# Softmax scaling moved from VectorE to ScalarE, the factor 100 folded into the tower's weights, another layout of the transposed weights, and 16 warm-up matmuls instead of 40

**Profiler page.** The page is one execution under the profiler, slowest core; times in us unless marked ns, Lnnn a source line. Parts: engine busy times, 40 slices in busy tenths (PEclk is TensorE's granted clock), DMA queues, the critical chain, the costliest instruction groups (busy, mean ns, idle before and its releaser), DMA issues.

```text
span 1252.4 us, 22399 instructions
## 1 busy us (share of the span) xinstructions
PE 1224.8 (98%) x9156; PEld 916.1 (73%) x9156; DVE 1110.7 (89%) x726; ACT 1010.8 (81%) x1062; POOL 448.9 (36%) x400
## 2 busy tenths in 40 slices
PE   7999999999999999999999999999999999999999
PEld 6677767777777776777777777777767777677766
DVE  4888899999999999899999999999999999999963
ACT  3788789887898888888888878888888888888762
POOL 7755432323433334332442332532332332331000
PEclk9999999999999999999999999999999999999999
DMA  3100000000000000000000000000000000000000
GB/s 97 26 18 16 14 16 12 18 13 14 18 15 15 18 14 16 18 14 14 18 16 13 18 17 11 20 16 12 18 15 12 19 18 12 16 18 10 1 1 1
DMA packets 10638, 20.79 MB, mean 17 GB/s; under 512 B 5029, under 2 KB 5802, under 8 KB 10538
## 3 DMA queue, kind: packets, MB, share of 16 engines
q0 software_dynamic: 8448, 17.32, 5.5%
q1 hardware_dynamic: 1946, 2.05, 0.6%
q10 hardware_dynamic: 144, 0.00, 0.0%
HBM read 19.34 MB, written 0.00 MB: 15 GB/s over the span
## 4 chain that ended last, share of the span: by engine, by line
PE 84%; DVE 11%; ACT 3%; issue 2%; DVEq 0%; POOL 0%; ACTq 0%; POOLq 0%
PE main_psum L602 21%; PE scores_psum L638 16%; PE main_psum L592 14%; PE main_psum L594 12%; PE main_psum L593 12%; DVE x L338 6%; PE main_psum L655 3%; DVE low L345 3%; PE main_psum L726 2%; PE main_psum L669 2%; ACT fm L468 1%; DVE normed_t L396 1%; ACT high L476 1%; PE main_psum L677 1%; DVE neg_max L370 0%
## 5 line engine op out<-in xcount | busy, mean ns | idle before, releaser
L468 ACT ACTIVATE fm<-main_psum,attn_bias 128x1056 f32<-128x1056 f32 x512 | 584.4, 1142 | 190.7 <-PE main_psum L594 185.6
L338 DVE TENSOR_TENSOR x<-fields 128x2112 f32<-128x2112 f32 (+1 forms) x257 | 602.1, 2346 | 78.5 <-PE main_psum L594 38.8
L242 POOL DMA_INDIRECT emb<-table,index x256 | 375.4, 1466 | 625.5 <-PE main_psum L655 564.5
L592 PE MATMUL main_psum<-high,attn_w_high 128*128 128x352 f32 x1016 | 409.3, 403 | 11.2 <-DVE low L345 10.6
L345 DVE TENSOR_TENSOR low<-x,high 128x1408 fp32r<-128x1408 f32 x254 | 400.7, 1619 | 3.9 <-ACT high L476 3.6
L602 PE MATMUL main_psum<-x,attn_w 128*128 128x352 f32 x1028 | 357.7, 470 | 9.3 <-ACT fm L468 7.5
L476 ACT ACTIVATE high<-x 128x1408 fp32r<-128x1408 f32 x254 | 348.4, 1372 | 4.6 <-DVE x L338 4.6
L594 PE MATMUL main_psum<-low,attn_w_high 128*128 128x352 f32 x1016 | 328.4, 323 | 0.0
L593 PE MATMUL main_psum<-high,attn_w_low 128*128 128x352 f32 x1016 | 327.5, 322 | 0.0
L592 PEld LDWEIGHTS main_psum<-high,attn_w_high 128*128 128x128 f32 x1016 | 191.1, 188 | 105.7 <-ACT fm L468 28.4
L638 PE MATMUL scores_psum<-fm,gnn_col 128*32 128x264 f32 x4096 | 254.4, 389 | 0.0
(11 more groups left out here) (60 smaller groups left out, 330.8 us busy)
## 6 DMA issues: line engine op xcount, KB each, us to landing
emb<-table,index POOLq DMA_INDIRECT x256, 2.9
w<-w_top SPq DMA_DIRECT2D x1, 768.0 KB, 4.5
gnn<-gnn_t SPq DMA_DIRECT2D x1, 512.0 KB, 3.5
w<-w_top SPq DMA_DIRECT2D x1, 512.0 KB, 5.4
weighted<-ids_cols SPq DMA_DIRECT2D x1, 132.0 KB, 2.3
last_emb<-table,index POOLq DMA_INDIRECT x8, 4.1
attn_w<-attn_w_t SPq DMA_DIRECT2D x1, 64.0 KB, 2.0
out<-result SPq DMA_DIRECT2D x4, 0.9 KB
```

Of the source, the lines that this page charges most:

```text
L242: nc.gpsimd.indirect_dma_start(out=emb[:, n % EMB_RING, v, :], out_offset=None, in_=table, in_offset=bass.IndirectOffsetOnAxis(ap=index[:, ...
L338: nc.vector.tensor_tensor(to.rearrange("p (g k i) -> p g k i", g=rows, k=SHIFTS), left, right, ALU.mult).then_inc(product_ready, 1)
L468: nc.scalar.activation(fm[:, s % FM_RING, HALF * part:HALF * (part + 1)].rearrange("p (c n) -> p c n", c=3), main_psum[:, at:at + 3, 0:CHU ...
L592: nc.tensor.matmul(to, attn_w_high[:, :], h, start=True, stop=False)
```

**Timings so far.**

| | before |
|---|---|
| median of 3 runs | 1256.19 us (1255.68 to 1256.33) |
| the profiled execution's own time | 1254.24 us |
| its span, first to last instruction | 1252.4 us |
| TensorE (PE) busy | 1224.8 us, 98% |
| VectorE (DVE) busy | 1110.7 us, 89% |
| ScalarE (ACT) busy | 1010.8 us, 81% |
| GpSimd (POOL) busy | 448.9 us, 36% |
| chain that ended last | PE 84%, DVE 11%, ACT 3%, issue 2% |
| mean granted TensorE clock | 1.000 |
| transpose to `normed_t` on VectorE (8 times), mean | 2.13 us |
| warm-up matmuls (80 records), start and end | 1.53 and 12.36 us |
| gathers of sets 0 and 3 issued | 5.28 and 9.02 us |
| first product of VectorE starts | 13.29 us |

**Task.**

```python
row, col = np.triu_indices(33, k=1)
inner = x[:, row] * x[:, col]                                   # 1024 x 528 x 128
fm = relu(einsum('bpd,ad->bpa', inner, attn_W) + attn_b)
scores = einsum('ba,bpa->bp', gnn_feature, fm)
attn = softmax(scores, axis=1)
attn_output = einsum('bp,bpd->bd', attn, inner) * 100.0
z = concatenate([gnn_feature, attn_output, gnn_feature], axis=1)
h = maximum(z @ W_top1 + b_top1, 0.0)                           # 384 -> 512
h = maximum(h @ W_top2 + b_top2, 0.0)                           # 512 -> 256
y = h @ W_top3
```

**Change tried.**

- The four multiplications of the softmax weights by one over their sum (`norm_parts`) are done by ScalarE: the first in the iteration with t = 0, the other three in that with t = 2, ahead of `make_high`; for the last tile they stand before the tower. VectorE keeps the reciprocal.
- The factor 100 is multiplied once into `w1[:, 1, :]`.
- `normed_t` is laid out field by field, so that the transpose writes contiguously, and the copies to `diag` read with a stride.
- 16 warm-up matmuls instead of 40.
- Of block 0, the wrapped columns and the last field of sets 1 to 3 are copied by ScalarE, where VectorE did it between the products.

```diff
-    WARM_UP = 40
+    WARM_UP = 16
-        normed_t = sb("normed_t", [P, TSETS, FIELDS])
+        normed_t = sb("normed_t", [P, FIELDS, TSETS])
...
@@ VectorE: block 0
-            def wrap_first(v):
-                to = fields[:, 0, GROUPS * v:GROUPS * (v + 1), :]
+            def wrap_first():
+                to = fields[:, 0, 0:GROUPS, :]
...
-                    dve.wait_ge(first_copied, v + 1)
-                    dve.wait_ge(first_wrapped, 2 * (v + 1))
+                    dve.wait_ge(first_copied, 1 + SIDE_COPIES * v)
+                    dve.wait_ge(first_wrapped, 2)
...
@@ VectorE: softmax
-            def softmax_norm(T):
+            def softmax_scale(T):
 
                 dve.wait_ge(exp_done, T + 1)
-                nc.vector.reciprocal(total[:, 1:2], total[:, 0:1]).then_inc(scale_step, 1)
-                dve.wait_ge(scale_step, 2 * T + 1)
-                nc.vector.tensor_scalar(total[:, 2:3], total[:, 1:2], 100.0, None, ALU.mult).then_inc(scale_step, 1)
-                dve.wait_ge(scale_step, 2 * T + 2)
-                wait(dve, weights_turned, T)
-                scale = total[:, 2:3]
-                low_rows = SHIFTS + 1
-                for to, source in (
-                        (normed[:, 0:low_rows, :], square[:, 0:low_rows, 0:KEPT]),
-                        (normed[:, low_rows:KEPT, SHIFTS:KEPT], square[:, low_rows:KEPT, SHIFTS:KEPT]),
-                        (normed[:, low_rows:FIELDS, 0:SHIFTS], square[:, low_rows:FIELDS, FIELDS:WRAPPED]),
-                        (normed[:, KEPT, SHIFTS:KEPT], square[:, SHIFTS:KEPT, KEPT])):
-                    nc.vector.tensor_scalar(to, source, scale, None, ALU.mult).then_inc(normed_ready, 1)
+                wait(dve, normed_ready, NORM_OPS * T)
+                nc.vector.reciprocal(total[:, 1:2], total[:, 0:1]).then_inc(scale_ready, 1)
...
-                nc.vector.transpose(normed_t[:, :, :].rearrange("p t i -> p i t"), normed[:, :, :]).then_inc(
-                    weights_turned, 1)
+                nc.vector.transpose(normed_t[:, :, :].rearrange("p i t -> p (i t)"),
+                                    normed[:, :, :].rearrange("p i j -> p (i j)")).then_inc(weights_turned, 1)
...
-            wrap_first(0)
+            wrap_first()
             product(0)
-            wrap_first(1)
             product(1)
-            wrap_first(2)
-            wrap_first(3)
...
                     nc.vector.tensor_tensor(w1[:, 0, :], w1[:, 0, :], w1[:, 2, :], ALU.add).then_inc(w1_summed, 1)
+                    nc.vector.tensor_scalar(w1[:, 1, :], w1[:, 1, :], 100.0, None, ALU.mult).then_inc(w1_summed, 1)
...
-                nc.vector.tensor_copy(diag[q, :, g, :], normed_t[q, :, :]).then_inc(last_diag_ready, 1)
+                nc.vector.tensor_copy(diag[q, :, g, :], normed_t[q, :, :].rearrange("p i t -> p t i")).then_inc(
+                    last_diag_ready, 1)
@@ ScalarE: block 0 (copy_first)
+                nc.scalar.activation(to[:, :, 0:KEPT], source, ACT.Copy).then_inc(first_copied, 1)
+                if v > 0:
+                    nc.scalar.activation(to[:, :, FIELDS:WRAPPED], source[:, :, 0:SHIFTS], ACT.Copy).then_inc(
+                        first_copied, 1)
+                    act.wait_ge(last_copied, 1)
+                    nc.scalar.activation(to[:, :, KEPT:FIELDS], last_t[:, 0, GROUPS * v:GROUPS * (v + 1)].rearrange(
+                        "p (g o) -> p g o", o=1), ACT.Copy).then_inc(first_copied, 1)
...
@@ ScalarE: fill_diag, normalize
-                nc.scalar.activation(diag[q, sets, g, :], normed_t[q, sets, :], ACT.Copy).then_inc(diag_ready, 1)
+                nc.scalar.activation(diag[q, sets, g, :], normed_t[q, :, sets].rearrange("p i t -> p t i"),
+                                     ACT.Copy).then_inc(diag_ready, 1)
...
+            def normalize(T, part):
+                act.wait_ge(scale_ready, T + 1)
+                wait(act, weights_turned, T)
+                to, source = norm_parts[part]
+                nc.scalar.activation(to, source, ACT.Copy, scale=total[:, 1:2]).then_inc(normed_ready, 1)
...
                 relu("A", e)
+                if t == 2 and T >= 1:
+                    for part in (1, 2, 3):
+                        normalize(T - 1, part)
                 if e + 2 < SETS:
                     make_high(e + 2)
...
                 relu("A", e + 1)
+                if t == 0 and T >= 1:
+                    normalize(T - 1, 0)
...
             exponentials(TILES - 1)
+            for part in range(NORM_OPS):
+                normalize(TILES - 1, part)
             act.wait_ge(tower_loaded, 80)
```

More of the change, by code:

```diff
@@ L89, in dlrm_tower_kernel @@
         neg_max = sb("neg_max", [P, 2])
-        total = sb("total", [P, 3])
+        total = sb("total", [P, 2])
         result = sb("result", [P, LANE])
@@ L136, in dlrm_tower_kernel @@
         exp_done = sem("exp_done")
-        scale_step = sem("scale_step")
+        scale_ready = sem("scale_ready")
         normed_ready = sem("normed_ready")
@@ L150, in dlrm_tower_kernel @@
         NORM_OPS = 4
+        square = weights[:, 0:FIELDS * WRAPPED].rearrange("p (i j) -> p i j", j=WRAPPED)
+        low_rows = SHIFTS + 1
+        norm_parts = [(normed[:, 0:low_rows, :], square[:, 0:low_rows, 0:KEPT]),
+                      (normed[:, low_rows:KEPT, SHIFTS:KEPT], square[:, low_rows:KEPT, SHIFTS:KEPT]),
+                      (normed[:, low_rows:FIELDS, 0:SHIFTS], square[:, low_rows:FIELDS, FIELDS:WRAPPED]),
+                      (normed[:, KEPT, SHIFTS:KEPT], square[:, SHIFTS:KEPT, KEPT])]
         turns = []
@@ L305, in _ @@
         def _(dve):
-            def wrap_first(v):
-                to = fields[:, 0, GROUPS * v:GROUPS * (v + 1), :]
+            def wrap_first():
+                to = fields[:, 0, 0:GROUPS, :]
                 dve.wait_ge(last_copied, 1)
-                nc.vector.tensor_copy(to[:, :, KEPT:FIELDS], last_t[:, 0, GROUPS * v:GROUPS * (v + 1)].rearrange(
+                nc.vector.tensor_copy(to[:, :, KEPT:FIELDS], last_t[:, 0, 0:GROUPS].rearrange(
                     "p (g o) -> p g o", o=1)).then_inc(first_wrapped, 1)
-                dve.wait_ge(first_copied, v + 1)
+                dve.wait_ge(first_copied, 1)
                 nc.vector.tensor_copy(to[:, :, FIELDS:WRAPPED], to[:, :, 0:SHIFTS]).then_inc(first_wrapped, 1)
@@ L364, in side_sums @@
                     final(n, main_psum[:, at + 1:at + 3, :])
-            square = weights[:, 0:FIELDS * WRAPPED].rearrange("p (i j) -> p i j", j=WRAPPED)
             def softmax_max(T):
@@ L430, in _ @@
                 if t == 0 and T >= 1:
-                    softmax_norm(T - 1)
+                    softmax_scale(T - 1)
                 if t == 2 and T >= 1:
@@ L440, in _ @@
             softmax_max(T)
-            softmax_norm(T)
+            softmax_scale(T)
             softmax_turn(T)
@@ L457, in copy_first @@
                 bank = main_psum[:, 3 + v, :] if v < 3 else scores_psum[:, 0, :]
-                nc.scalar.activation(fields[:, 0, GROUPS * v:GROUPS * (v + 1), 0:KEPT],
-                                     bank[:, 0:P].rearrange("p (g j) -> p g j", g=GROUPS), ACT.Copy).then_inc(
-                                         first_copied, 1)
+                to = fields[:, 0, GROUPS * v:GROUPS * (v + 1), :]
+                source = bank[:, 0:P].rearrange("p (g j) -> p g j", g=GROUPS)
+                nc.scalar.activation(to[:, :, 0:KEPT], source, ACT.Copy).then_inc(first_copied, 1)
[5 more added lines that the diff above has]
+                        "p (g o) -> p g o", o=1), ACT.Copy).then_inc(first_copied, 1)
             def relu(kind, s):
@@ L612, in main_b @@
                 else:
-                    pe.wait_ge(first_copied, BSETS)
-                    pe.wait_ge(first_wrapped, 2 * BSETS)
+                    pe.wait_ge(first_copied, 1 + SIDE_COPIES * (BSETS - 1))
                 at = slot("B", s)
@@ L731, in _ @@
             pe.wait_ge(tower_loaded, 80)
-            pe.wait_ge(w1_summed, 1)
+            pe.wait_ge(w1_summed, 2)
             pe.wait_ge(relu_done, 2 * SETS)
```

**Predicted.** The prediction took TensorE to bound the steady part, with VectorE full only around seven softmaxes, where TensorE waits for `low`. From 1256.2 us it took 8 for the tiles and 4 for the start: 1244 us, range 1239 to 1249.

**Effect.** The kernel now needs 1.2% more time.

The change made the kernel slower: 1271.58 us median (1268.45 to 1271.83, 4 runs) against 1255.93 us (1254.59 to 1256.33, 4 runs), a ratio of 1.0121, 95% interval 1.0103 to 1.0138.

The account below looks back on a forecast made before the run.

Parts of the forecast that it names:

- the layout was counted as zero: Tiles, VectorE's transpose: no longer writing with a stride, it may get up to 1 us faster; nothing counted for it.
- the way to slower: Tiles: ScalarE's ordered work delays `high` and ReLUs 1.6 us, strided reads as much; TensorE follows; 1266 us, slower 0.03.
- ScalarE's room: A tile's first and second iterations: multiplications add about 0.6 and 1.0 us where ScalarE idled 0.29 and 0.52 us.
- The gain in the tiles: Around seven softmaxes: 1.6 us a tile off VectorE, some 1.1 left after late `high`; 8 of 9.1 us gained.
- The start: Before the first product: the shorter warm-up ends near 6.3 us instead of holding TensorE until 12.1; 4 us gained.
- the 4.5 us: Start: first product near 8.9 us instead of 13.29, later ones following back to back, so 4.5 us gained.
- The clock: Start: a gap until 8 us may slow the first real matmuls again, up to 2 us back; 0.5 counted.
- The end: After the last softmax: scaling ahead of ScalarE's first tower copy may cost 0.3 us, left out of the sum.

**Why the prediction was wrong.**

The prediction was 1244 us, faster by 12 us, of which 8 were to come from the tiles and 4 from the start. The kernel took 1271.58 us, 15.7 us slower than before.

**The main cause is the new layout of `normed_t`.** It makes ScalarE read the transposed weights with a step of 128 bytes when it copies them to `diag`. The large copy (32x792) went from 875 to 1662 ns, the small one (32x264) from 423 to 683 ns, 4.2 us more on ScalarE in each tile. The copies stand ahead of ReLUs in ScalarE's order. At the matmuls with ScalarE's `high` TensorE waited 15.8 us for ReLUs over the kernel, where it had not waited for any before, and 1.3 us with the old layout put back. The two block periods (of four sets each) with the large copies went from 18.43 and 18.44 to 19.41 and 19.67 us. With the old layout alone put back the changed kernel took 1254.69 us, 16.9 us less; with the new layout alone put into the kernel before it took 1271.32 us, 15.4 us more.

- **The step that failed: the layout was counted as zero.** The prediction granted the transpose up to 1 us for its contiguous write and counted nothing, which was near enough (2.13 to 1.27 us). It did not put the reads of the copies into the sum at all. It named them only in the way to slower, as making the copies longer "by as much" as the 1.6 us of scaling, where they became 4.2 us longer, and gave the whole side 3%. The row of the transpose itself carried the warning: 1056 numbers took 2.13 us with a strided write. A step does not vanish when a layout is turned, it goes to the other side, and here from one write of VectorE to eight copies in each tile, on ScalarE.
- **ScalarE's room was read too generously.** It had been idle 0.29 and 0.52 us in the iterations that got the scaling, and the prediction took that for room. That nearly held: the multiplications took 1.9 us in one tile, forecast 1.6, and TensorE waited 0.21 us for a ReLU there. The iterations of the copies were not looked at. In the kernel before, the second ReLU behind a large copy waited only 0.30 us for TensorE at 369.61 us, and the copy became 0.79 us longer.
- **The gain in the tiles was mis-sized.** 8 us were expected from taking 1.6 us a tile off VectorE. With only the layout put back a tile took 148.19 us instead of 148.93, which is 5.2 us over seven tiles. The mechanism was right: TensorE's waits for `low`, the part of the products that VectorE splits off, fell from 10.6 to 4.5 us, while 1.3 us of waits for ReLUs came in. The three multiplications stand ahead of ScalarE's `high`, and VectorE waited 0.39 us for it, forecast near 0.5. That this is what keeps the remaining waits for `low` alive is likely, but no run tested it.
- **The start went the other way: 4 us of gain were expected, 5.2 us of loss measured (at the first softmax maximum).** VectorE's first product started at 8.82 us, forecast 8.9, as it depends on the gather of set 0; that the warm-up ended at 7.8 us and not near 6.3 did not matter. What failed is that the 4.5 us were taken as gained from there on. TensorE transposes the embeddings of set 3 before its first turn, and by the prediction's own figure they land near 11.6 us, while that turn had started at 14.69 us: about 3 us could be had at most. They were transposed at 12.49 us, as their gather now took 1.91 us to write beside the products instead of 0.95, and the turn started at 12.76 us, 1.9 us early. It ended 0.2 us early, by the clock (below).
- **Then the gathers came late.** Those that fell among VectorE's products took up to 3.14 us instead of 0.94 to write: each that was held ended 0.8 to 0.9 us after a product had ended. The last-field gather of tile 1 was so written at 19.4 to 21.9 us instead of 15.7, beside the loads of the tower's weights, and landed only 4.8 us after that. TensorE waited 6.3 us for it. With those loads held until it had landed, in a single execution, the first side copy (ScalarE's copy of block 1 to `fields`) came at 26.46 us, where it had come at 27.94 us in the kernel before and at 33.02 us after the change. So the start gave 1.5 us there. With 40 warm-up matmuls put back alone the changed kernel took 1267.18 us, 4.4 us less, and nobody waited for that gather.
- **The clock cost more than was counted, and twice.** The granted clock fell to half between 10 and 12 us, after TensorE had done only single transpositions between waits since the warm-up ended at 7.8 us, and the first turn took 3.73 us instead of 2.01: 1.7 us, of which 0.5 had been counted and up to 2 allowed. It was back at full by 18 us and fell again while TensorE waited for the gather. The turn behind that wait took 3.73 us instead of 2.04, 1.7 us for which the prediction had no term.
- **The end** was left out, at 0.3 us, and cost 1.7 us: the first tower copy came behind 1.8 us of scaling, and the last two copies to `diag` took 4.06 us instead of 2.21, so that TensorE waited 0.96 us for ScalarE there. With the old layout back the stretch from the last softmax maximum to the end was 0.5 us longer than before.

The Trainium skill, on its page SBUF — State Buffer, in the note on cachelines under Door 1: The DMA port swizzle, says that SBUF has lines of 16 bytes and that each access that crosses to a new line pays a penalty, so that fp32 can be strided for free over 4 numbers. The trace agrees in kind: a step of 32 numbers took the copy of 792 from 875 to 1662 ns, and the transposed write with a step of 33 took 2.13 us, 1.27 without it.

The same page, under Who interferes with whom, says that a VectorE instruction with two SBUF inputs contends with a GpSimd instruction that reads SBUF. The gathers here read their indices from SBUF, and the trace agrees with their times: one issued at 11.20 us, 0.03 us behind a product's start, lasted until 14.34 us, 0.8 us after that product's end at 13.52 us. No run tested that it is the read of the indices that is held.

**What to carry to other kernels.**

When a layout is turned so that its writer becomes contiguous, cost every reader with the new step, count how many there are, and look at what stands behind them in their engine's order; where the ReLUs wait only 0.3 us for TensorE there is 0.3 us of room, whatever the engine's share of busy time says. When an early stage is moved forward, look at what else its consumer waits for, and at what it will run beside: here the consumer could start 1.9 us earlier and not 4.5, the earlier products made gathers late, and a bulk load that had been behind a small gather came beside it. A load that is needed much later should wait for the last small transfer that is needed now: with the old layout back that was worth about 3 us (1254.69 to 1251.53 us, on two chips).

**What the runs showed of the hardware that was not expected.**

- ScalarE's copy of 32x792 fp32 numbers took 875 ns with contiguous reads and 1662 ns with reads at a step of 128 bytes; VectorE's copy of 32x1056 took 702 and 1078 ns. The write to `diag` was the same.
- VectorE's transpose of 128x1056 fp32 took 2.13 us writing at a step of 132 bytes, and 1.27 us writing contiguously.
- An indirect gather of GpSimd takes 0.94 us to write when VectorE is idle, and up to 3.14 us beside VectorE's products of two SBUF operands; it then ends 0.8 to 0.9 us after one of them has ended. Which of the two starts first decides: at 19.41 us, 0.03 us ahead of a product, a gather took 0.94 us; at 19.40 us, behind one that had begun at 18.70 us, 2.47 us. The product behind the gather was not held in turn: it took 2.37 us, the other 2.36 us.
- With 16 warm-up matmuls the granted clock fell from 1.00 to half between 10 and 12 us, after TensorE had done only single transpositions between waits since the warm-up ended at 7.8 us; a turn of six matmuls took 3.73 us at half and 1.94 to 2.04 us at full.
- A gather of one column landed 1.7 us after it was written with the DMA queues free of the tower's loads and 4.8 us after beside loads of 1.28 MB.
